# Where two small scale products stand in VectorE's order, and which engine adds epsilon and negates the mean

**Trace summary.** The page is one execution under the profiler, slowest core; times in us unless marked ns, Lnnn a source line. Parts: engine busy times, 40 slices in busy tenths (PEclk is TensorE's granted clock), DMA queues, the critical chain, the costliest instruction groups (busy, mean ns, idle before and its releaser), DMA issues. The chain is left out here.

```text
span 1941.5 us, 44004 instructions
## 1 busy us (share of the span) xinstructions
PE 1790.9 (92%) x12967; PEld 1650.4 (85%) x12968; DVE 1424.7 (73%) x4507; ACT 1222.8 (63%) x2553; POOL 1036.5 (53%) x1152
## 2 busy tenths in 40 slices
PE   4799999999999999999999999975999999999997
PEld 3688888888888888888888888862899999999997
DVE  5688898889898889888889898868555555333332
ACT  3567767676767676767666767552566656555554
POOL 2322556455555565545555655436344444777777
PEclk8899999999999999999999999985999999999999
DMA  4301112211121112111211221033344345677775
GB/s 115 81 1 44 45 45 67 67 45 45 55 79 45 46 58 76 45 46 62 71 46 45 65 68 34 23 132 99 112 130 129 121 126 149 120 130 122 127 129 68
DMA packets 125289, 151.26 MB, mean 78 GB/s; under 512 B 17904, under 2 KB 112667, under 8 KB 125085
## 3 DMA queue, kind: packets, MB, share of 16 engines
q1 hardware_dynamic: 84902, 79.92, 15.2%
q0 software_dynamic: 38784, 67.82, 14.4%
q10 hardware_dynamic: 1402, 1.08, 0.2%
HBM read 76.69 MB, written 74.15 MB: 78 GB/s over the span
## 5 line engine op out<-in xcount | busy, mean ns | idle before, releaser
L1274 POOL TENSOR_TENSOR rs<-vp,minus_half 128x4 f32<-128x4 f32 (+1 forms) x128 | 172.3, 1346 | 544.1 <-DVE vp L803 438.1
L1317 POOL DMA_INDIRECT routed<-pay,idx x248 | 273.2, 1102 | 87.3 <-issue 86.7
L1350 POOL DMA_INDIRECT out<-ysb,isel x136 | 211.3, 1554 | 68.7 <-issue 50.4
L1227 DVE TENSOR_TENSOR hTl<-bank,hTh 128x512 fp32r<-128x512 f32 x136 | 94.1, 692 | 201.4 <-ACT hTh L714 201.4
L1347 POOL DMA_INDIRECT out<-ysb,isel x136 | 133.2, 979 | 171.7 <-DVE ysb L1237 148.8
L714 ACT ACTIVATE hTh<-bank 128x512 fp32r<-128x512 f32 x136 | 81.2, 597 | 221.6 <-PE bank L1602 221.6
L1378 PE MATMUL bank<-xThB,w0h 128*128 128x512 f32 x384 | 163.2, 425 | 22.9 <-DVE hl L757 22.8
L794 DVE BATCH_NORM_STATS2 st<-x 128x6 f32<-128x256 f32 x512 | 178.8, 412 | 2.2 <-DMA x<-in_x 2.0
L1221 DVE SCALAR_TENSOR_TENSOR gTl<-bank,gTh 128x512 fp32r<-128x512 f32 x136 | 94.1, 692 | 98.4 <-ACT gTh L704 98.4
L1378 PE MATMUL bank<-w1h,gTh 128*128 x544 | 165.7, 305 | 0.4
L1380 PE MATMUL bank<-w1h,gTl 128*128 x544 | 154.6, 284 | 0.0
(11 more groups left out here) (263 smaller groups left out, 6631.5 us busy)
## 6 DMA issues: line engine op xcount, KB each, us to landing
g<-routed SPq DMA_DIRECT2D x272, 130.5 KB, 2.4
adj<-in_adj SPq DMA_DIRECT2D x31, 512.0 KB, 4.9
x<-in_x SPq DMA_DIRECT2D x31, 512.0 KB, 4.2
out<-ysb,isel POOLq DMA_INDIRECT x272, 3.5
routed<-cst SPq DMA_DIRECT2D x32, 130.5 KB, 5.2
routed<-pay,idx POOLq DMA_INDIRECT x256, 4.6
w1l<-in_w SPq DMA_DIRECT2D x16, 256.0 KB, 5.8
adj<-in_adj ACTq DMA_DIRECT2D x1, 512.0 KB, 5.0
```

Source lines behind the costliest of these rows:

```text
L1274: G.tensor_tensor(rs[q][:, 0:cols], vp[q][:, 0:cols], minus_half[:, 0:cols], ALU.pow).then_inc(pow_ready[q], 1)
L1317: G.indirect_dma_start(out=routed[i], out_offset=bass.IndirectOffsetOnAxis(ap=idx[s][:, i, t:t + 1], axis=0), in_=pay[s][:, t, :], in_offs ...
L1350: G.indirect_dma_start(out=out, out_offset=at, in_=ysb[q][:, i, :], in_offset=None, bounds_check=TOK - 1, oob_is_err=False, compute_op=ALU ...
```

**Timings so far.**

| | value |
|---|---|
| median of 3 runs | 1944.0 us |
| profiled execution | 1943.31 us (span 1941.5 us) |
| TensorE (PE) busy | 1790.9 us, 92% |
| VectorE (DVE) busy | 1424.7 us, 73% |
| ScalarE (ACT) busy | 1222.8 us, 63% |
| GpSimd (POOL) busy | 1036.5 us, 53% |

**Task.**

```python
def _layernorm(x, axis=-1, eps=1e-5):
    m = jnp.mean(x, axis=axis, keepdims=True)
    v = jnp.var(x, axis=axis, keepdims=True)
    return (x - m) / jnp.sqrt(v + eps)
...
x = x + _L0_gnn_ref(_layernorm(x), adj, W0, b0)   # degree ** -0.5 on both sides, relu
x = x + _L0_ffn_ref(_layernorm(x), ...)           # shared MLP + 2 of 4 experts
x = x + _L1_gnn_ref(_layernorm(x), adj, mask, W1, b1)  # dis = (deg + 1 + EPS) ** -0.5, adj + I
x = x + _L1_ffn_ref(_layernorm(x), ...)           # 2 of 8 experts
```

**Patch.**

`scales(n)` leaves the end of the step before, and is called in the middle of the pair's own step, behind the residual of M0. Its results are awaited by M1 of pair c and no longer by M0. VectorE no longer writes variance plus epsilon and the negated mean (`vp`). GpSimd adds epsilon to the aggregate itself, takes the mean from it, and negates later: for "0" and "2" within an operation it had, for "1" and "3" with one more. `row_scales` adds epsilon inside its product.

```diff
@@ ScalarE, step
                 if A:
-                    act.wait_ge(scale_ready, val(a, 1, 1))
                     for q in range(2):
                         conv_out("M0", a, q, dsc[slot(a)][:, 0, :])
...
                 if C_:
+                    act.wait_ge(scale_ready, val(c, 1, 1))
                     conv_out("M1", c, 0, dsc[slot(c)][:, 2, :])
@@ VectorE, stats
                 ins.then_inc(mv_ready[q], 1)
-                dve.wait_ge(mv_ready[q], val(n, 1, 1))
-                V.tensor_scalar(vp[q][:, 12:16], mv[q][:, :, 0], -1.0, None, ALU.mult)
-                V.tensor_scalar(vp[q][:, 0:T], mv[q][:, :, 1], LN_EPS, None, ALU.add).then_inc(var_ready[q], 1)
@@ VectorE, degree_factors
-                V.tensor_scalar(vp["0"][:, 8:12], deg[:, :], 1.0, DEG_EPS, ALU.add, ALU.add).then_inc(var_ready["0"], 1)
+                V.tensor_scalar(vp["0"][:, 8:12], deg[:, :], 1.0, DEG_EPS, ALU.add, ALU.add).then_inc(deg_shifted, 1)
@@ VectorE, row_scales
-                V.tensor_tensor(pay[s][:, :, D + 3:D + 4], vp["3"][:, 0:T].unsqueeze(2), rs["3"][:, 0:T].unsqueeze(2), ALU.mult).then_inc(row_scaled, 1)
+                V.scalar_tensor_tensor(out=pay[s][:, :, D + 3:D + 4], in0=mv["3"][:, :, 1:2], scalar=LN_EPS, in1=rs["3"][:, 0:T].unsqueeze(2),
+                                       op0=ALU.add, op1=ALU.mult).then_inc(row_scaled, 1)
@@ VectorE, step
                 if A:
                     for q in range(2):
                         residual(a, "M0", q)
+                    scales(a)
...
                 if starts(k):
-                    scales(nxt)
                     rows_low(nxt, "0", xnA, xhA, xlA)
@@ GpSimd, power
-                per = 2 if q == "0" else 1
-                pool.wait_ge(var_ready[q], val(n, per, per))
+                pool.wait_ge(mv_ready[q], val(n, 1, 1))
+                G.tensor_tensor(vp[q][:, 0:T], mv[q][:, :, 1], ln_eps[:, :], ALU.add).then_inc(var_ready[q], 1)
+                pool.wait_ge(var_ready[q], val(n, 1, 1))
+                if cols > T:
+                    pool.wait_ge(deg_shifted, val(n, 1, 1))
                 G.tensor_tensor(rs[q][:, 0:cols], vp[q][:, 0:cols], minus_half[:, 0:cols], ALU.pow).then_inc(pow_ready[q], 1)
                 pool.wait_ge(pow_ready[q], val(n, 1, 1))
                 if q not in rows_sc:
-                    G.tensor_tensor(rs[q][:, 12:16], vp[q][:, 12:16], rs[q][:, 0:T], ALU.mult).then_inc(rstd_ready[q], 1)
+                    G.tensor_tensor(rs[q][:, 12:16], mv[q][:, :, 0], rs[q][:, 0:T], ALU.mult).then_inc(nb_steps[q], 1)
+                    pool.wait_ge(nb_steps[q], val(n, 1, 1))
+                    G.tensor_tensor(rs[q][:, 12:16], rs[q][:, 12:16], minus_ones[:, 0:T], ALU.mult).then_inc(rstd_ready[q], 1)
                     return
...
-                G.tensor_tensor(rs[q][:, 12:16], vp[q][:, 12:16], rs[q][:, 0:T], ALU.mult).then_inc(nb_steps[q], 1)
+                G.tensor_tensor(rs[q][:, 12:16], mv[q][:, :, 0], rs[q][:, 0:T], ALU.mult).then_inc(nb_steps[q], 1)
...
-                G.tensor_scalar(rs[q][:, 12:16], rs[q][:, 12:16], LIFT, None, ALU.add).then_inc(nb_steps[q], 1)
+                G.tensor_scalar(rs[q][:, 12:16], rs[q][:, 12:16], -1.0, LIFT, ALU.mult, ALU.add).then_inc(nb_steps[q], 1)
```

More of the change, by code:

```diff
@@ L123, in build @@
         minus_half = keep("minus_half", [P, 16])
+        ln_eps = keep("ln_eps", [P, T])
         warm = keep("warm", [P, 1])
@@ L237, in build @@
         deg_ready = sem("deg_ready")
+        deg_shifted = sem("deg_shifted")
         var_ready = {q: sem("var_ready" + q) for q in "0123"}
@@ L240, in build @@
         xn_ready = {q: sem("xn_ready" + q) for q in "0123"}
-        nb_steps = {q: sem("scale_steps" + q) for q in "02"}
+        nb_steps = {q: sem("scale_steps" + q) for q in "0123"}
         rows_hi, rows_lo = {q: sem("rows_hi" + q) for q in "02"}, {q: sem("rows_lo" + q) for q in "02"}
@@ L1134, in _ @@
             V.memset(minus_half[:, :], -0.5)
+            V.memset(ln_eps[:, :], LN_EPS)
             V.memset(ch["lg"][:, :, :], KEY_FLOOR)
@@ L1161, in _ @@
             degree_factors(first)
-            scales(first)
             fold(0)
```

**Forecast.** TensorE, busy 92% of the span, was taken to bound the kernel, with at most 38 us of its waits for xlA and hl to win. Terms of 4 + 11 = 15 us gave 1929 us, range 1915 to 1940.

**Effect.** Run time went down by 1.0%.

The changed kernel takes 1925.45 us (median of 4 runs, 1923.74 to 1925.66), the kernel before 1944.26 us beside it: a ratio of 0.9899, 95% interval 0.9883 to 0.9914. That is 18.8 us less; 1929 us was forecast. The profiled span went from 1941.5 to 1923.6 us.

A forecast was written before the change was run, and what follows sets the result against it.

The forecast's parts named there:

- The moved products give nothing, since xlA takes over their wait: Ahead of xlA: with the 1.25 us product gone, xlA itself waits for GpSimd's L1302, so removing the products wins nothing.
- xlA gains 0.15 us, by GpSimd's earlier start: At xlA: two small operations fewer bring the shifted degree about 0.15 us sooner, in 25 steps, 4 us.
- GpSimd's power started no later for its own addition: On GpSimd: its own addition takes the place of the 0.3 us it waited, so its power starts no later.
- From xlA to hl two statistics save 0.19 us each: VectorE has no slack there; two statistics lose their two operations, 0.38 us together in some 30 steps, 11 us.
- The sum: 0.15 us in 25 steps and 0.38 us in some 30: 4 + 11 = 15 us, to 1929 us.
- It ends slower if the scatters hold the moved products: Mid-step scatter issues hold both products 1.1 us each: 0.9 us lost in 31 steps, 1972 us; slower given 0.06.
- If xlA is not held, 1912 us: At xlA: if GpSimd does not hold it, 0.6 us more falls off and 1912 us is near.

**Why the prediction was right, and which term was mis-sized.**

**The main cause.** The kernel got faster because VectorE no longer writes variance plus epsilon and the negated mean behind each of the four statistics. With this part of the change alone the kernel took 1927.33 us, with the move of the products alone 1946.72, against 1943.20 before. Of the four places two matter most: with the two operations put back behind norms 2 and 3 alone, the changed kernel went from 1925.45 back to 1938.25 us, and TensorE's wait for hl from 12.5 to 22.2 us. Those two statistics stand between xlA (the low part of the next pair's rows, which opens TensorE's step) and the first hl (a low part; writing it frees the bank that the first expert product fills), a stretch in which VectorE waits for nothing but its own results and at whose end TensorE waits. By the ordinary steps (those without the loop's jump back) putting back the pairs behind norms 2 and 3 costs 0.58 us a step and putting back those behind norms 0 and 1 alone 0.19: 0.77 of the 0.81 us that a step got shorter.

**"The moved products give nothing, since xlA takes over their wait": right.** The second product of `scales` (L818) had taken 1.25 us ahead of xlA. The prediction read that as GpSimd's time, because the product and GpSimd's last operation of `add_loops` both ended at 711.8 in the step at 710 us. In the changed kernel xlA went from 1.21 to 1.96 us. With the move alone the ordinary step stayed at 38.36 us. With the last operation of `add_loops` put behind xlA in the kernel before, the same product took 0.16 us and the kernel 1924.82, against 1943.20. The Trainium skill, page SBUF — State Buffer, section Who interferes with whom, has the rule: VectorE and GpSimd share a pair of SBUF ports as an exclusive lock, and a VectorE instruction with two SBUF inputs contends for it with a GpSimd instruction that reads SBUF. The traces here agree, with 1.25 against 0.16 us for the product and 1.96 against 1.23 for xlA. The same section of the Trainium skill says that issue order decides who blocks, and that a copy can contend too, if its operands allow a mode that uses both ports; here a copy that began 0.03 us ahead of GpSimd's operation took 0.16 us, and one that began 0.21 us behind it 1.09. It goes the other way round too: in the second step of the kernel before, that last operation of `add_loops` began 0.64 us behind xlA's start (59.58 against 58.94) and took 2.14 us instead of 1.27.

**"xlA gains 0.15 us, by GpSimd's earlier start": right in kind, too small.** TensorE's wait for xlA went from 0.61 to 0.30 us in the ordinary step. From VectorE's second addition to x before it (which TensorE times) to the end of GpSimd's operation it was 1.90 us before and is 1.68 now, 0.22 less; and xlA, already waiting, finishes 1.08 us behind the release, where it took 1.15 with the product in between. With two operations put back behind norms 0 and 1 the 1.68 was 1.89 again, and TensorE's wait 0.53. GpSimd's power started no later for its own addition, as forecast: 0.36 us behind the aggregate's end (590.13 to 590.49), where it had been 0.35 (716.62 to 716.97).

**"From xlA to hl two statistics save 0.19 us each": the mis-sized term.** It is 0.27 us each. The prediction counted from the end of the aggregate (716.62) to the next work (716.80), which is 0.18. But without the wait on the aggregate's own semaphore the next statistics start 0.09 us before the aggregate has ended: from start to start 0.56 us became 0.29. Twice 0.27 is 0.54; putting the pairs back cost 0.58 us a step.

**The sum: right by its range, in part by luck.** Forecast were 0.53 us in a step (0.15 and 0.38), measured 0.81 in an ordinary one. That would be some 23.5 us in 29 steps. 17.1 us came in the 21 ordinary ones measured and some elsewhere, but the five steps with the loop's jump gave nothing and were 2.1 us longer together (40.31 to 40.73 each). Too small a gain and an uncounted loss came out near each other: 15 us forecast, 18.8 measured.

The prediction had no term for the steps with a jump. In them TensorE's clock counts: over the five such steps of the changed kernel the mean granted clock was 0.96, 1.00, 0.92, 0.92 and 0.93, and they took 40.16, 38.99, 41.66, 41.73 and 41.13 us. Only in the one at full clock did TensorE still wait for hl (0.79 us); in the slower ones no wait of TensorE for VectorE was over 0.2 us, so time won on VectorE could buy next to nothing there. The kernel before had a clock of 1.00 in one of its five and 0.96 in four, none lower. Whether the change makes the clock fall more often isn't shown by one trace each: in the other six kernels 0.92 or 0.93 stood in none to three of the five steps.

**"It ends slower if the scatters hold the moved products": did not happen.** They took 0.16 and 0.15 us in all 32 steps, while GpSimd was issuing scatters in the step shown.

**"If xlA is not held, 1912 us": did not arise.** In the changed kernel xlA was held (1.96 us). With the last operation of `add_loops` put behind xlA the changed kernel took 1910.06 us.

**What stays open.** With the move alone the kernel was 3.5 us slower, by an interval that excludes zero, and the trace puts it into the five steps with the jump (41.26 instead of 40.31 us). There VectorE's first operation behind the jump (it writes xTlB) started 3.06 to 3.54 us after the end of xlA, in the kernel before 2.14 to 2.39: on average 1.0 us later, beside steps that are 0.95 us longer. In three of the five nothing that the profile shows held it ("issue"); in the kernel before it waited for ScalarE each time. The first such step with the move alone, and below it the same of the kernel before:

```profile
364.07 1.29 DVE L763 SCALAR_TENSOR_TENSOR xTlB<-bank,xThB 128x512 fp32r<-128x512 f32 x2 [2.55 <-issue]
```

```profile
364.05 1.29 DVE L763 SCALAR_TENSOR_TENSOR xTlB<-bank,xThB 128x512 fp32r<-128x512 f32 x2 [1.67 <-ACT xThB L526]
```

Why it starts later there, and whether that alone makes the steps longer, wasn't tested. The steps with a jump took 40.0 to 41.3 us on average in the eight kernels.

**What to carry to other kernels.**

When an operation on four elements reads 1.25 us and the same operation elsewhere 0.15, look at what the other engine ended at that moment, and ask who waits next if the operation goes. Here the next one inherited the hold: moving the held products away gave nothing, and moving the holder gave 18.4 us in the kernel before. Small operations are worth removing where their engine has no idle time up to the point at which the bottleneck waits. The worth is read from start to start (0.56 us became 0.29), since a wait on one's own semaphore also keeps the next operation from overlapping.

**What the runs showed of the hardware.**

TensorE pauses at the loop's jump, and in most of these steps its clock falls behind the pause. In one step of the changed kernel TensorE paused 2.16 us before L1494 ("issue"), and its clock then fell. The windows of that step (length, busy time of PE, PEld, DVE, ACT, POOL, granted clock, DMA share, GB/s):

```profile
808.00:814.00 6.00, 5.19 (x45) 4.99 (x43) 3.90 (x7) 5.97 (x13) 5.60 (x10) 1.00 0.02 4
815.00:819.00 4.00, 3.65 (x20) 3.68 (x21) 1.58 (x2) 0.00 (x0) 0.00 (x0) 0.62 0.03 8
819.00:823.00 4.00, 4.00 (x21) 4.00 (x20) 2.69 (x6) 1.41 (x3) 0.00 (x0) 0.53 0.01 2
826.00:830.00 4.00, 4.00 (x24) 3.46 (x24) 3.50 (x16) 3.97 (x9) 2.89 (x5) 1.00 0.06 21
```

The granted clock was 0.62 and 0.53 on average in the eight microseconds behind the pause, so for most of that time at the lower of its levels of 1.2 and 2.4 GHz, and full again by 826. A 128x256 product took 0.41 us there against 0.28 in the rest of the step. The kernel before had such a stretch too: a pause of 1.94 us, and a granted clock of 0.57 from 674 to 678 us. It does not fall each time: behind a pause of 1.51 us in the changed kernel, and of 1.57 in the kernel before, the clock stayed full over the whole step, but it fell behind one of 1.55 and one of 1.52.
